# Two one-column activations per scan step on ScalarE in an eight-core decoder layer

**Profiler page.** How to read it: one execution, slowest core, us unless ns; L and a number is a source line. 1 busy time by engine, 2 the same in 40 slices (tenths; PEclk the granted TensorE clock), 3 DMA queues, 4 the chain that set the end, 5 groups by cost and what they waited for, 6 DMA issues and landing times.

```text
span 485.8 us, 9509 instructions; the slowest of 8 cores (480.4 to 485.8 us)
## 1 busy us (share of the span) xinstructions
PE 436.9 (90%) x3320; PEld 304.6 (63%) x3320; DVE 337.5 (69%) x512; ACT 242.2 (50%) x325; POOL 90.6 (19%) x100
## 2 busy tenths in 40 slices
PE   0798799999999937757999999999999999999997
PEld 0556666666665525333985885867858678587683
DVE  2678958888888888886486685683875748748131
ACT  1579636655552533752465663563553636636020
POOL 5355634554531003012600000000000000000000
PEclk9899699999999967958999999999999999999999
DMA  5977577353466942010687478475594774843001
GB/s 129 279 211 162 112 164 161 97 180 96 97 144 197 304 160 86 3 44 1 210 268 240 151 228 263 154 230 169 160 291 124 247 221 134 279 130 110 2 1 43
DMA packets 59775, 76.23 MB, mean 157 GB/s; under 512 B 6544, under 2 KB 43920, under 8 KB 59344
## 3 DMA queue, kind: packets, MB, share of 16 engines
q1 hardware_dynamic: 58576, 75.51, 53.6%
q10 hardware_dynamic: 1152, 0.12, 0.2%
HBM read 70.50 MB, written 0.92 MB: 147 GB/s over the span
## 4 chain that ended last, share of the span: by engine, by line
PE 66%; DVE 12%; issue 8%; ACT 6%; POOL 2%; DMA 2%; SPq 1%; DVEq 1%; POOLq 0%; ACTq 0%
PE ps L1310 19%; PE ps L1311 19%; PE ps L1312 19%; PE ps L1466 3%; DMA spread_c<-in_upT 2%; PE ps L1450 1%; PE ps L1453 1%; SPq L484 1%; POOL xs L562 1%; DVE win L944 1%; PE ps L1557 1%; DVE wsc L1140 1%; ACT decays L727 1%; DVE cacc L890 1%; PE ps L1438 1%
## 5 line engine op out<-in xcount | busy, mean ns | idle before, releaser
L1310 PE MATMUL ps<-bT,win 128*128 128x256 bf16 x256 | 69.8, 273 | 1.0 <-DVE cT L1238 1.0
L1311 PE MATMUL ps<-cT,win 128*128 128x256 bf16 x256 | 69.8, 273 | 0.0
L1312 PE MATMUL ps<-bT,workb 128*128 128x256 bf16 x256 | 69.8, 273 | 0.0
L1312 PE MATMUL ps<-bT,win 128*128 128x256 bf16 x256 | 69.8, 273 | 0.0
L1310 PE MATMUL ps<-bT,worka 128*128 128x256 bf16 x256 | 69.8, 273 | 0.0
L1311 PE MATMUL ps<-cT,worka 128*128 128x256 bf16 x256 | 69.8, 273 | 0.0
L1290 DVE TENSOR_TENSOR gs<-cacc,ps 128x512 f32<-128x512 f32 x32 | 21.9, 683 | 55.4 <-ACT cacc L825 55.2
L825 ACT ACTIVATE cacc<-ps 128x512 f32<-128x512 f32 x32 | 18.8, 588 | 62.6 <-PE ps L1312 62.6
L817 ACT ACTIVATE xn<-gs 128x512 bf16<-128x512 f32 x32 | 20.1, 629 | 59.8 <-DVE gs L1290 57.5
L1293 DVE TENSOR_TENSOR spread_c<-gs,xn 128x512 bf16<-128x512 f32 x32 | 23.3, 728 | 27.0 <-ACT xn L817 27.0
L1273 DVE TENSOR_TENSOR workb<-room,worka 128x1024 bf16<-128x1024 f32 x32 | 37.4, 1221 | 2.8 <-ACT worka L647 2.8
(11 more groups left out here) (274 smaller groups left out, 979.1 us busy)
## 6 DMA issues: line engine op xcount, KB each, us to landing
room<-in_downT SPq DMA_DIRECT2D x32, 512.0 KB, 5.3
room<-in_gateT SPq DMA_DIRECT2D x30, 512.0 KB, 5.2
room<-in_upT SPq DMA_DIRECT2D x30, 512.0 KB, 5.4
room<-in_winT SPq DMA_DIRECT2D x4, 1024.0 KB, 14.3
spread_c<-cums SPq DMA_DIRECT2D x16, 256.0 KB, 5.3
room<-decays SPq DMA_DIRECT2D x64, 64.0 KB, 2.5
et<-spread SPq DMA_DIRECT2D x8, 448.0 KB
wst<-in_woutT SPq DMA_DIRECT2D x8, 256.0 KB, 6.9
```

Of the source, the lines that this page charges most:

```text
L1310: nc.tensor.matmul(dst, wh, mh, start=first, stop=False)
L1311: nc.tensor.matmul(dst, wh, ml, start=False, stop=False)
L1312: return nc.tensor.matmul(dst, wl, mh, start=False, stop=last)
```

**Timings so far.**

| what | value |
|---|---|
| time, median of 3 | 486.6 us (486.57 to 487.37) |
| profiled execution, span | 485.8 us, slowest core 1 |
| spans of the eight cores | 480.4 to 485.8 us |
| PE, DVE, ACT, POOL busy over the span | 90%, 69%, 50%, 19% |
| chain that ended last | PE 66%, DVE 12%, issue 8%, ACT 6% |
| stretch 92.90 to 106.30 us, one step | PE busy 13.15, DVE 11.72, ACT 8.18, POOL 6.83 of 13.40 us |
| table loads under the decays' Exp, 50 to 145 us | 7, 9.0 us |
| table loads under `conv_out`'s Silu, 50 to 145 us | 6, 7.7 us |

**Reference program.**

```python
def reference(x, f, ctx, ...):
    # 1. state-space layer (all before the quantised layer)
    proj = layernorm(x) @ in_proj_w.T
    gate, xBC, dt = split(proj)                    # 1024, 1280, 64 columns
    xBC = silu(conv_b + causal_conv4(xBC, conv_w)) # 10 tiles of 128 channels
    dt = softplus(dt + dt_bias); A = -exp(A_log)
    y = ssd(x_part * dt, dt * A, Bm, Cm)           # exp(cumulated decays), chunks of 64
    hg = (y + D * x_part) * silu(gate)
    x = x + (hg * rsqrt(mean(hg * hg) + eps) * norm_w) @ out_proj_w.T
    # 2. gated layer with int8-like rounding
    x = x + quantised_expert(layernorm(x), f, ctx)
    # 3. eight dense experts, weighted by a top-p router
    for e in range(8):
        out += (silu(x @ gate_w[e].T) * (x @ up_w[e].T)) @ down_w[e].T * w[:, e:e + 1]
    return x + out
```

**Change tried.** Two spare one-column tiles are added. A one-column Silu stands directly behind the Exp of the decays, in steps i = -1 to 6, and a one-column Exp directly behind `gate_silu` in steps i = -1 to 5. Their inputs are a column of ones, their outputs are read by nobody, and they neither wait on nor signal a semaphore.

```diff
         spare = sb("spare", [P, 1])
+        idle_silu = sb("idle_silu", [P, 1])
+        idle_exp = sb("idle_exp", [P, 1])
...
                     act.wait_ge(subd, n + 1)
                     own.link(nc.scalar.activation(eb[n % 2], eb[n % 2], ACT.Relu, scale=-1.0))
                     nc.scalar.activation(eb[n % 2], eb[n % 2], ACT.Exp, scale=-1.0).then_inc(ed, 1)
+                    nc.scalar.activation(idle_silu[:], ones, ACT.Silu)
                 if i == 6:
                     gate_silu(n)
                 if i == -1:
...
                 if 0 <= n < NX - 1:
                     gate_silu(n)
+                    nc.scalar.activation(idle_exp[:], ones, ACT.Exp)
                 if i == 6:
                     weight_high(0)
                     weight_high(1)
```

**Estimate beforehand.** TensorE and VectorE were taken as nearly full in scan steps of about 13.4 us; 1.5 us about every second step shifts the taps 4.5 us by step 5, 3.8 us net after absorption: 490.4 us, range 488.2 to 492.6 us.

**Effect.** Run time went up by 2.1%.

The kernel got slower. In the first measurement the ratio to the kernel before is 1.0212 (95% interval 1.0113 to 1.0312), from runs of 493.7 and 500.7 us; that is some 10 us, or about 497 us. The same kernel, measured again beside the experiments, took 492.5 us (median of 4, 491.3 to 494.1) against 487.1 us: ratio 1.0112 (1.0079 to 1.0144), or 5.4 us.

A forecast was written before the change was run, and what follows sets the result against it.

The forecast's parts named there:

- Its sum of 3.8 us: Net loss expected for the whole kernel: taps shifted by up to 4.5 us by step 5, less some absorbed at the weight load.
- That no load is removed, and two are moved: ScalarE, each scan step: the Exp load moves behind the gate's Silu, the Silu load ahead of conv_in; none disappears.
- That `conv_in` is delayed by 1.28 + 0.20 = 1.5 us: ScalarE: Silu load and activation precede conv_in, delaying it and VectorE's taps 1.5 us, plus up to 0.2 us from the other activation.
- That `conv_out` gains nothing from losing its load: ScalarE: conv_out loses its own load, but its input comes as much later, so it ends where it did.
- That the delay counts in every second step: Loop from conv_in through VectorE, TensorE and gate back takes two steps, so 1.5 us is added about every second step.
- 4.5 us over the five steps: VectorE's taps in the scan were to shift by about 1.5, 1.5, 3, 3, 4.5 us in steps 1 to 5.
- That the Exp's load costs next to nothing where it lands: ScalarE: load moves behind the gate's Silu, still ahead of Relu; gains nothing and adds one activation of 0.20 us.
- Some is absorbed there: At the weight load fed by step 5's mask, part of the shift was to vanish, leaving 3.8 us net.
- weight load of 11.23 us: Load that the chain that ended last reaches from the mask by SyncE's queue; step 5's mask was to pass it the delay.

**Why the prediction was right in its direction and too low in its size.**

The main cause: the one-column Silu draws its table load of 1.28 us in ahead of `conv_in`, the first convolution term that VectorE is already waiting for, and out of a wait of 2.75 us in which it may run unseen. `conv_in` starts 2.48 us after the decays' Exp in place of 0.96 us. With the Silu moved behind `conv_in` and everything else kept, the time is 488.3 us in place of 492.5 us, against 487.1 us for the kernel before; with 1.6 us of plain Copies in its place, and no load moved, it is 490.9 us. This accounts for 5.4 us. The first measurement, 1.0212 or about 497 us, holds some 5 us more: in one of its two runs two cores worked at about 0.8 of TensorE's clock for 100 us.

The step of the prediction that failed is a term that its sum put at nothing: TensorE's granted clock. Its sum of 3.8 us was counted at full clock throughout. In the 500.7 us run cores 2 and 3, at 0.81 and 0.78 of the clock from 80 to 180 us, ended at 495.7 and 499.2 us, the other six at 484.2 to 490.1 us. Why the clock fell on these two cores is open.

- **That no load is removed, and two are moved: right.** Both stand in each step, in new places.
- **That `conv_in` is delayed by 1.28 + 0.20 = 1.5 us: right.** It is 1.52 us (2.48 less 0.96). The Trainium skill, "ScalarE: Activation LUTs", section "What ACT_TABLE_LOAD costs", gives 1283 ns for the load, which the rows here bear out with 1.28 us. It adds a drain of about 1380 ns, 2.66 us in all for a switch of tables; as an estimate from these figures and the 0.20 us of the activation, `conv_in` would have been some 2.9 us late. In this kernel the rows show 1.52 us from the load and its activation together, and the measurement decides.
- **That `conv_out` gains nothing from losing its load: right.** It waited 2.75 us before and 2.76 us after.
- **That the delay counts in every second step, since the loop from `conv_in` through VectorE, TensorE and the gate takes two steps: right in the counting, a little high in the size.** On an undisturbed core steps of 13.45 us became 14.81, 13.44, 14.80, 13.71 and 14.54 us. With six plain Copies ahead of `conv_in`, a delay of about 3.2 us, they were 14.7 to 15.1 us on a core near full clock and not 16.6 (13.45 + 3.2), so two steps grew by 1.35 us for 1.52 us of delay and by 2.9 us for 3.2 us. The sum had 4.5 us over the five steps, and they grew by 3.95 us. That the loop runs by way of the gate is read from the waits and was not tried by itself.
- **That the Exp's load costs next to nothing where it lands: right in the steps.** With only the one-column Exp added, on a chip whose cores 0 to 3 had a lower clock with either kernel, cores 4 to 7 were 0.9 us longer in the median, with only the one-column Silu the median core was 3.1 us longer. Six steps took 82.5 us with the Exp and 82.4 us before, so where the 0.9 us arise is open.
- **"Some is absorbed there", at the weight load behind the scan, 3.8 us net: wrong.** Nothing of note is absorbed. The shift of the scan on an undisturbed core is 4.0 us over five steps, and the rest of its span is 345.4 us after and 345.6 us before. That the net of 3.8 us is so near 4.0 us is luck: a shift put 0.5 us too high and 0.7 us taken off for nothing cancel. The way was wrong as well: the mask was to pass the delay to a weight load of 11.23 us, but that load has left the chain of the core looked at, and the delay arrives through TensorE and VectorE.
- **The term that the sum lacked, TensorE's clock, on the cores that kept full clock on the whole.** Over the four later runs of the changed kernel the median core lost 4.8 us and the slowest 5.4 us, 1.4 us more than the 4.0 us of the loop. Short falls of the clock after waits for VectorE are one candidate for the difference, the added Exp and the long operations of VectorE beside GpSimd are others; their shares were not separated. Such falls are not the change's alone: between 80 and 150 us the unchanged kernel shows them on two of eight cores, and the changed one in its second profiled execution on four. The granted clock of core 4 of the changed kernel, with TensorE's busy time, by stretches of 2 us:

```profile
80.00:82.00 2.00, 0.32 (x3) 1.00 1.07 245
82.00:84.00 2.00, 1.20 (x11) 1.00 0.72 162
84.00:86.00 2.00, 2.00 (x12) 0.52 0.82 133
86.00:88.00 2.00, 2.00 (x10) 0.50 0.70 158
88.00:90.00 2.00, 2.00 (x34) 0.50 0.20 61
90.00:92.00 2.00, 2.00 (x40) 0.78 0.10 25
```

The columns are the stretch, its length, busy time with the number of matmuls, the granted clock, the DMA share and GB/s. TensorE waits 1.68 us for VectorE and, a little later, 0.81 us; then it works at 0.50 of its clock (1.2 GHz) until about 91 us, and a block that takes 1.10 us at full clock takes 1.97 us. That step lasts 17.8 us, against 14.8 us for a long step at full clock. Of these 3.0 us the lower clock makes 1.9 us (from the second wait to the block of 64 matmuls it is 4.77 us in place of 2.90 us), and 1.1 us is the first wait, 1.68 us in place of 0.57 us, which follows an addition of VectorE that took 2.77 us while GpSimd was at work, in place of 0.70 us.

The forecast was 490.4 us, with 488.2 to 492.6 us as its range. The first measurement, about 497 us, lies above it; the four later runs, with 492.5 us as their median, lie at its upper edge. In those four no core had a mean clock under 0.951, so the clock of cores 2 and 3 is no fixed part of the change. The unchanged kernel had mean clocks of 0.86 to 0.90 on four cores in one of 13 runs, and no trace of it was kept that would show where; whether the change makes a lower clock more frequent is open.

**What to carry to other kernels.**

A one-column activation that pulls a table load forward belongs behind the last instruction that another engine waits for, at the start of ScalarE's own wait. Here one line up or down decided over 4.2 us, with the same loads in both places. And even in the right place it brought nothing (488.3 against 487.1 us); in the trace before, from 62 to 140 us of core 1, no engine's wait is put down to the Silu that it made earlier. Before moving a load, look for who waits on the instruction behind it.

In a pipeline over several engines, follow the delay round its loop and divide by the number of steps that the loop spans. Here 1.5 us counted in every second step, which showed as long and short steps in turn.

**What the runs showed of the hardware that was not expected.**

Short waits of TensorE can be followed by a loss longer than they are. Two of them, 1.68 and 0.81 us within some 4 us, were followed by about 7 us at 0.50 of the clock, on core 4. On core 1 of the same execution waits of 0.57 and 0.80 us within 2.3 us left the clock at 1.00. The length of the waits does not decide it alone: in the unchanged kernel waits of 0.64 and 0.81 us on core 7 were followed by 0.50 from 98 to about 101 us, and waits of 0.63 and 0.81 us on core 3 by no fall.

Some operations of VectorE on two tiles take 1.8 to 2.9 us in place of 0.4 to 1.0 us, in the kernel before and after. On cores 3, 4, 6 and 7 before and cores 3 to 7 after, GpSimd was forming the decays each time, and the operation of VectorE ended 0.3 to 0.6 us after it. Core 4 after the change, then core 7 before it:

```profile
71.56 2.77 DVE L1016 TENSOR_TENSOR workb<-workb,et 128x384 f32<-128x384 f32 x1
71.50 2.43 POOL L580 TENSOR_TENSOR decays<-spread_c,worka 128x1024 f32<-128x1024 f32 x1 [4.09 <-DMA room<-decays]
```

```profile
84.35 2.39 DVE L1016 TENSOR_TENSOR workb<-workb,et 128x256 f32<-128x256 f32 x1 [0.17 <-DVE workb L1012]
83.62 2.84 POOL L578 TENSOR_TENSOR decays<-spread_c,worka 128x1024 f32<-128x1024 f32 x1 [2.49 <-DMA room<-decays]
```

On cores where GpSimd begins under the taps, as at 68.65 us on core 0 before, the taps take their 2.45 us and the addition behind them 0.62 us. GpSimd had waited for a transfer (4.09 and 2.49 us in these rows), so its late start sets whether the two meet; that is read from the traces and was not tried.

Two cores of one die can hold a granted clock of 0.81 while the other two keep full clock. Core 2 of the changed kernel, all engines' busy time, with the granted clock, DMA share and GB/s at the end of the row:

```profile
80.00:180.00 100.00, 98.93 (x752) 59.48 (x752) 76.83 (x130) 49.03 (x71) 33.36 (x29) 0.81 0.56 158
```

Cores 0 and 1 had 1.00 in the scan from 100 to 140 us. At 0.81 TensorE is busy for 98.9 of 100 us, and steps on core 2 last 14.81, 14.81 and 14.82 us (99.47 to 129.10 us and the one ahead): all alike, with no long and short ones in turn. There TensorE sets the pace, and the delay on ScalarE is hidden behind it; that last is read from the trace and was not tried.
